# Capped attention: the Q, K and V projections as one fp32r split product per tile of tokens

**Profiler page.** How to read it: one execution, slowest core, us unless ns; L and a number is a source line. 1 busy time by engine, 2 the same in 40 slices (tenths; PEclk the granted TensorE clock), 3 DMA queues, 4 the chain that set the end, 5 groups by cost and what they waited for, 6 DMA issues and landing times. The chain is left out here.

```text
span 3387.1 us, 94408 instructions
## 1 busy us (share of the span) xinstructions
PE 3033.0 (90%) x40200; PEld 2035.0 (60%) x40200; DVE 2548.9 (75%) x3529; ACT 2007.7 (59%) x3086; POOL 2397.4 (71%) x1596
## 2 busy tenths in 40 slices
PE   7899999978989898998988998999769999999899
PEld 3444444447767677777766777677545455555487
DVE  5666666657777777778778777877558988888777
ACT  4555555546666666666666666666547777777522
POOL 5444444459999999999999899989537777777500
PEclk9999999989999999999999999999979999999999
DMA  1000000013223222322322232222200000000001
GB/s 64 6 7 6 6 7 6 6 46 90 57 60 85 76 58 66 91 60 63 91 65 59 65 90 65 66 64 65 52 9 4 4 4 4 4 4 4 4 22 30
DMA packets 88958, 138.33 MB, mean 41 GB/s; under 512 B 19808, under 2 KB 36064, under 8 KB 87776
## 3 DMA queue, kind: packets, MB, share of 16 engines
q1 hardware_dynamic: 88544, 132.31, 14.6%
HBM read 30.53 MB, written 1.05 MB: 9 GB/s over the span
## 5 line engine op out<-in xcount | busy, mean ns | idle before, releaser
L1311 POOL TENSOR_TENSOR b_rn<-b_ss,minus_half 128x16 f32<-128x16 f32 x192 | 561.8, 2926 | 6.1
L510 POOL TENSOR_TENSOR a_prob<-a_prob,a_scale 128x1024 f32<-128x1024 f32 (+1 forms) x192 | 278.2, 1466 | 388.3 <-DVE a_scale L577 206.3
L1299 POOL TENSOR_TENSOR b_t<-b_t 128x1024 f32<-128x1024 f32 x192 | 456.4, 2377 | 116.6 <-DVE b_t L1152 114.8
L1316 POOL TENSOR_TENSOR b_hat<-b_t,b_rn 128x1024 f32<-128x1024 f32 x192 | 365.4, 1903 | 13.8
L1779 ACT ACTIVATE c_prob<-c_psS 128x2048 f32<-128x2048 f32 x128 | 239.9, 1874 | 186.9 <-PE c_psS L1637 105.5
L1814 POOL TENSOR_TENSOR c_acc<-c_acc,c_pairs 128x1024 f32<-128x1024 f32 x96 | 227.7, 2372 | 94.0 <-DVE c_pairs L1885 94.0
L446 ACT ACTIVATE a_prob<-a_psS,a_nmax 128x512 f32<-128x512 f32 (+3 forms) x384 | 219.3, 579 | 114.2 <-DVE a_nmax L551 113.0
L829 PE MATMUL b_psC<-ident,b_hat 128*128 128x128 f32 x1536 | 228.8, 279 | 57.7 <-ACT b_KT L996 23.1
L551 DVE TENSOR_REDUCE a_nmax<-a_psS 128x2 f32<-128x1024 f32 (+1 forms) x193 | 182.8, 947 | 105.7 <-PE a_psS L319 82.8
L1648 PE MATMUL c_psO<-c_prob,c_V 128*64 128x512 f32 x1024 | 248.0, 605 | 0.0
L1782 ACT ACTIVATE c_prob<-c_prob 128x2048 f32<-128x2048 f32 x128 | 244.9, 1914 | 4.0
(11 more groups left out here) (259 smaller groups left out, 8076.7 us busy)
## 6 DMA issues: line engine op xcount, KB each, us to landing
b_win<-b_v SPq DMA_DIRECT2D x576, 128.0 KB
b_win<-b_v SPq DMA_DIRECT2D x384, 64.0 KB
b_w_raw<-in_b_wqkv SPq DMA_DIRECT2D x5, 1536.0 KB, 7.6
b_wo<-in_b_wo SPq DMA_DIRECT2D x6, 512.0 KB, 3.5
e_w_gu<-in_e_gate_up SPq DMA_DIRECT2D x18, 128.0 KB, 2.0
b_w<-in_b_w SPq DMA_DIRECT2D x6, 341.0 KB, 3.3
a_wb<-in_a_wqkv SPq DMA_DIRECT2D x9, 192.0 KB, 2.4
a_wa<-in_a_wqkv SPq DMA_DIRECT2D x9, 192.0 KB, 2.3
```

What stands on the lines that cost most here:

```text
L510: nc.gpsimd.tensor_tensor(prob[:, i % 4, :, c * CH:c * CH + n], prob[:, i % 4, :, c * CH:c * CH + n], spread(scale[:, i % 2, c, :], 2, n), ...
L1299: nc.gpsimd.tensor_tensor(t1[:, x, :], t1[:, x, :], t2[:, x, :], ALU.add).then_inc(pchain, 1)
L1311: nc.gpsimd.tensor_tensor(rn[:, x, :], ss[:, x, :], m.minus_half[:, 0:H], ALU.pow).then_inc(pchain, 1)
L1316: nc.gpsimd.tensor_tensor(hat[:, u, 1 - x, :].rearrange("p (hp e f) -> p e hp f", e=2, f=DH), t1[:, x, :].rearrange("p (e hp f) -> p e hp ...
```

**Timings so far.**

| what | us |
|---|---|
| time, median of 3 runs | 3404.63 (3401.42 to 3405.97) |
| the profiled execution: its own time, its span | 3389.28, 3387.1 |
| the capped attention's slots | from 2515.3 to about 3190 in the trace |
| one half of the batch of one pair, first score to first score | 42.3 while routing is done beside it |
| 660 us of that stage (2526 to 3186): PE, DVE, ACT, POOL busy | 639.55, 577.77, 475.04, 485.99 |
| in these 660 us: DVE idle until PE's projection of Q and K, of V | 53.5, 17.9 |
| in these: ACT's Tanh idle until PE's scores, until DVE's pair addition | 99.5, 67.7 |
| one VectorE lower part out of PSUM, 128x512 (L1863) | 0.75 |
| one V group of four tiles on TensorE, from its start to the next work's (2665.42 to 2666.51) | 1.09 |
| the small norm operation L1874, median of 34 | 0.174 |
| one VectorE copy of 128x512 out of PSUM (L1847, L1853) | 0.69 |

**Task.**

```python
def _L1_attn_ref(tokens, norm_w, Wq, Wkv, Wo, q_gamma, k_gamma):
    x = _rmsnorm(tokens, norm_w)
    q = x @ Wq
    kv = x @ Wkv
    k, v = jnp.split(kv, 2, axis=-1)
    q, k, v = (split(q), split(k), split(v))
    q = _head_rmsnorm(q, q_gamma)
    k = _head_rmsnorm(k, k_gamma)
    sim = jnp.einsum('bhid,bhjd->bhij', q, k)
    sim = jnp.tanh(sim / SOFTCLAMP) * SOFTCLAMP
    sim = sim * DIM_HEAD ** (-0.5)
    attn = jax.nn.softmax(sim, axis=-1)
    out = jnp.einsum('bhij,bhjd->bhid', attn, v)
    ...
    return out @ Wo
```

**Change tried.** The activations `xrT` and the weights `w` of the projection are held as an upper and a lower fp32r part (`xr_hi`, `xr_lo`, `w_hi`, `w_lo`). Each tile of tokens gets one product of 384 columns, Q, K and V side by side, made of three fp32r matmuls, where it had two f32 ones of 256 and 128 columns. All eight tiles of a half are projected in its first two slots, four in each, two before and two after the product with V, and VectorE copies each out with one copy of 384 columns. The first `key_sums` goes from slot 1 to slot 2, in front of the product with V, and the first `project_out` from slot 3 to slot 4. ScalarE makes the upper part of the next weights in slot 4 of a pair's first half, and GpSimd the lower part after its last norm product there. The norm stage in front makes both parts of the activations, ScalarE the upper and VectorE the lower one. `hat` and `pairs` lie in memory that earlier stages used.

```diff
+            act.wait_ge(m.w_in, 16)
+            nc.scalar.activation(m.c_w_hi[:, :], m.c_w[:, :], ACT.Copy).then_inc(w_upper, 1)
             act.wait_ge(in_, 32)
             for c in range(NCH):
                 act.wait_ge(r_ps, c + 1)
-                nc.scalar.activation(m.xrT[:, c * CH:(c + 1) * CH], psN[:, c % 2, :], ACT.Copy, scale=norm_w[:, 0:1])\
-                    .then_inc(r_ready, 1)
+                nc.scalar.activation(m.xr_hi[:, c * CH:(c + 1) * CH], psN[:, c % 2, :], ACT.Copy, scale=norm_w[:, 0:1])\
+                    .then_inc(r_upper, 1)
...
+            pool.wait_ge(w_upper, 1)
+            nc.gpsimd.tensor_tensor(m.c_w_lo[:, :], m.c_w[:, :], m.c_w_hi[:, :], ALU.subtract)
...
+            dve.wait_ge(in_, 32)
+            for c in range(NCH):
+                dve.wait_ge(r_upper, c + 1)
+                v.scalar_tensor_tensor(out=m.xr_lo[:, c * CH:(c + 1) * CH], in0=psN[:, c % 2, :], scalar=norm_w[:, 0:1],
+                                       in1=m.xr_hi[:, c * CH:(c + 1) * CH], op0=ALU.mult, op1=ALU.subtract)\
+                    .then_inc(r_ready, 1)
...
-    USES, FIRST = 14, 10
+    USES, FIRST = 16, 12
+    AHEAD, BEHIND, KSLOT = ((0, 1), (4, 5)), ((2, 3), (6, 7)), 2
...
-        qk = sb("qk", [P, NT, 2 * P])
-        V = sb("V", [P, NT, P])
+        qkv = sb("qkv", [P, NT, 3 * P])
+        qk, V = qkv[:, :, 0:2 * P], qkv[:, :, 2 * P:3 * P]
         sq = sb("sq", [P, 4, 2 * P])
-        hat = sb("hat", [P, 2, 4, 2 * P])
+        hat = m.branchT[:, :].rearrange("p (i t f) -> p i t f", i=2, t=4)
...
-                sp.wait_ge(pp_ps, use(g, 0, 8))
-                sp.dma_start(wo[:, :], d["c_wo"][bass.ds(g, 1)].rearrange("g f d -> (g f) d")).then_inc(wo_in, 16)
-                sp.wait_ge(pp_ps, use(g, 0, 8))
+                if g > 0:
+                    sp.wait_ge(w_split, START + g)
                 sp.dma_start(w[:, :], d["c_wqkv"][bass.ds(g + 1, 1)].rearrange("g d x f -> (g d) (x f)"))\
                     .then_inc(w_in, 16)
+                sp.wait_ge(pp_ps, use(g, 0, 11))
+                sp.dma_start(wo[:, :], d["c_wo"][bass.ds(g, 1)].rearrange("g f d -> (g f) d")).then_inc(wo_in, 16)
...
-            def queries_keys(n, u, b, t2):
+            def project(n, u, b, t):
                 bank(n)
-                for j in range(2):
-                    t = b * TB + 2 * t2 + j
-                    last = nc.tensor.matmul(psP[:, u % 2, j * 2 * P:(j + 1) * 2 * P], m.xrT[:, t * P:(t + 1) * P],
-                                            w[:, 0:2 * P], start=True, stop=True)
-                last.then_inc(pp_ps, 1)
-
-            def values_in(n, u, b, i):
-                bank(n)
-                for j in range(4):
-                    t = b * TB + 4 * i + j
-                    last = nc.tensor.matmul(psP[:, u % 2, j * P:(j + 1) * P], m.xrT[:, t * P:(t + 1) * P],
-                                            w[:, 2 * P:3 * P], start=True, stop=True)
-                last.then_inc(pp_ps, 1)
+                tokens = slice((b * TB + t) * P, (b * TB + t + 1) * P)
+                split_product(nc, psP[:, u % 2, 0:3 * P], m.xr_hi[:, tokens], m.xr_lo[:, tokens], w_hi[:, :], w_lo[:, :])\
+                    .then_inc(pp_ps, 1)
...
+                    if (half, p) == (1, 0):
+                        pe.wait_ge(w_split, START + g + 1)
+                    if p < KSLOT:
+                        for t in AHEAD[p]:
+                            project(use(g, i, t), t, b, t)
+                    elif p == KSLOT:
+                        key_sums(use(g, i, 8), 8, g, 2 * half)
                     elif p == 4:
-                        transposes(use(g, i, 8), 8, groups + 1, 0, 1)
+                        transposes(use(g, i, 9), 9, groups + 1, 0, 1)
                     elif p == 5:
-                        transposes(use(g, i, 9), 9, groups + 1, 0, 0)
+                        transposes(use(g, i, 11), 11, groups + 1, 0, 0)
                     elif p == 6:
-                        transposes(use(g, i, 11), 11, groups + 2, 1, 1)
+                        transposes(use(g, i, 13), 13, groups + 2, 1, 1)
                     elif p == 7:
-                        transposes(use(g, i, 12), 12, groups + 2, 1, 0)
+                        transposes(use(g, i, 14), 14, groups + 2, 1, 0)
                     values(g, i)
-                    if p == 0:
-                        queries_keys(use(g, i, 1), 1, b, 1)
-                    elif p == 1:
-                        key_sums(use(g, i, 3), 3, g, 2 * half)
-                    elif p == 2:
-                        values_in(use(g, i, 5), 5, b, 0)
-                    elif p == 3:
-                        project_out(use(g, i, 7), 7, use(g, i, 3), g, 2 * half)
+                    if p < KSLOT:
+                        for t in BEHIND[p]:
+                            project(use(g, i, t), t, b, t)
+                    elif p == 4:
+                        project_out(use(g, i, 10), 10, use(g, i, 8), g, 2 * half)
                     elif p == 5:
-                        key_sums(use(g, i, 10), 10, g, 2 * half + 1)
+                        key_sums(use(g, i, 12), 12, g, 2 * half + 1)
                     elif p == 7:
-                        project_out(use(g, i, 13), 13, use(g, i, 10), g, 2 * half + 1)
+                        project_out(use(g, i, 15), 15, use(g, i, 12), g, 2 * half + 1)
...
+                    if i == HALF // 2:
+                        act.wait_ge(w_in, START + 16 * (g + 2))
+                        act.wait_ge(pp_ps, use(g, 0, 8))
+                        nc.scalar.activation(w_hi[:, :], w[:, :], ACT.Copy).then_inc(w_upper, 1)
...
-                    squares(use(g, i, 2), b, 0, groups)
+                    squares(use(g, i, 4), b, 0, groups)
                     norms(0, groups)
                     add_keys(g, i + 1)
-                    squares(use(g, i, 5), b, 1, groups + 1)
+                    squares(use(g, i, 8), b, 1, groups + 1)
                     normed(b, 0, groups, use(g, i, 0) - 1)
                     add_keys(g, i + 2)
                     add_keys(g, i + 3)
                     norms(1, groups + 1)
                     normed(b, 1, groups + 1, use(g, i, 0) - 1)
+                    if half == 0:
+                        pool.wait_ge(w_upper, START + g + 1)
+                        nc.gpsimd.tensor_tensor(w_lo[:, :], w[:, :], w_hi[:, :], ALU.subtract).then_inc(w_split, 1)
...
+            def projected(n, u, b, t):
                 dve.wait_ge(pp_ps, n + 1)
-                t = b * TB + 2 * t2
-                v.tensor_copy(qk[:, t:t + 2, :], psP[:, u % 2, :].rearrange("p (t f) -> p t f", f=2 * P))\
-                    .then_inc(pp_out, 1)
-
-            def values_in(n, u, b, i):
-                dve.wait_ge(pp_ps, n + 1)
-                t = b * TB + 4 * i
-                v.tensor_copy(V[:, t:t + 4, :], psP[:, u % 2, :].rearrange("p (t f) -> p t f", f=P)).then_inc(pp_out, 1)
+                v.tensor_copy(qkv[:, b * TB + t, :], psP[:, u % 2, 0:3 * P]).then_inc(pp_out, 1)
...
-                    queries_keys(use(g, i, 0), 0, b, 0)
+                    projected(use(g, i, 0), 0, b, 0)
+                    projected(use(g, i, 1), 1, b, 1)
                     add_pair(g, i)
-                    queries_keys(use(g, i, 1), 1, b, 1)
-                    queries_keys(use(g, i, 2), 2, b, 2)
+                    projected(use(g, i, 2), 2, b, 2)
+                    projected(use(g, i, 3), 3, b, 3)
+                    projected(use(g, i, 4), 4, b, 4)
+                    projected(use(g, i, 5), 5, b, 5)
                     norms(0, groups)
                     add_pair(g, i + 1)
-                    divide(use(g, i, 3), 3, g, 2 * half)
-                    queries_keys(use(g, i, 4), 4, b, 3)
+                    projected(use(g, i, 6), 6, b, 6)
+                    projected(use(g, i, 7), 7, b, 7)
+                    divide(use(g, i, 8), 8, g, 2 * half)
                     add_pair(g, i + 2)
-                    values_in(use(g, i, 5), 5, b, 0)
-                    values_in(use(g, i, 6), 6, b, 1)
                     norms(1, groups + 1)
                     add_pair(g, i + 3)
-                    add_out(use(g, i, 7), 7, 2 * half)
                     if half == 1:
                         dve.wait_ge(factor_done, START + g + 3)
-                    heads_out(use(g, i, 8), 8, b, 0, 1)
+                    heads_out(use(g, i, 9), 9, b, 0, 1)
                     add_pair(g, i + 4)
+                    add_out(use(g, i, 10), 10, 2 * half)
...
```

More of the change, by code:

```diff
@@ L1403, in second_norm @@
         names = ("in_ dchain x_ps stat_done pow_done offset_done xn_ready xr_ready n_ps n_ready r_ps r_ready logits_ps "
-                 "score_done").split()
+                 "score_done r_upper w_upper").split()
         (in_, dchain, x_ps, stat_done, pow_done, offset_done, xn_ready, xr_ready, n_ps, n_ready, r_ps, r_ready, logits_ps,
-         score_done) = map(sem, names)
+         score_done, r_upper, w_upper) = map(sem, names)
```

(64 more changed lines are left out.)

**Effect.** The kernel needs nearly the same time, 0.44% more.

The changed kernel took 3417.62 us (median of 6 runs, 3416.19 to 3423.96) beside 3404.83 us for the kernel before on the same chip (6 runs, 3398.01 to 3408.06). The ratio is 1.0044 with a 95% interval from 1.0032 to 1.0055, so the change made the kernel slower by 0.44%, or 15 us by the ratio. The profiled execution of the changed kernel took 3416.19 us. Lengths of stages are therefore compared, and not the two spans.

A forecast was written before the change was run, and what follows sets the result against it. TensorE was taken to set the pace of slots 0 to 3, VectorE afterwards. From 3404.6 us, 13 us of attention gain and 3 us of norm-stage cost gave 3394.6, predicted as 3395 us, range 3370 to 3413.

The forecast's parts named there:

- the Tanh of block 4 starts about 1 us later: In each half, the reciprocal, now after all eight copies, was to delay the pair addition of block 2 and so this Tanh.
- strongest way to the other side: Block 4's Tanh delayed 1 us each half, nothing giving it back, plus 3 us norm stage: 3424 us; slower had chance 0.20.
- The gain of 0.8 us a half: In the attention, the part of TensorE's 2.2 us a half expected to shorten the kernel, 13 us in all.
- The step that failed: In each half, most of TensorE's 2.2 us was to become idle time, since block 5's Tanh waited 2.76 us anyway.
- another chain: Before block 5's Tanh: block 3's pair addition behind a 2.40 us norm operation; start no earlier than before, GpSimd work unchanged.
- TensorE's saving: In the projections: 6.4 us a half replaced by 4.2 us, some 2.2 us saved, 35 us over 16 halves as ceiling.
- four lower parts of 0.75: In the norm stage, added work of four lower parts, 0.75 us each, was to lengthen its tail by 3 us.

**Why the prediction was wrong: a late reciprocal in front of an addition that was due.**

The prediction was 3395 us, 10 us faster. The kernel became 0.44% slower, 3417.6 us. A half, below, is one half of the batch for one pair of heads. It takes eight slots, one for each block of scores.

**The main cause.** The first key sums of a half moved behind all eight projections, from slot 1 to slot 2. The reciprocal that needs them stands ahead of the pair addition of block 2 on VectorE. It now begins when that addition is almost due, so VectorE first waits 1.8 us for the key sums and then does 4.0 us of reciprocal and division while ScalarE's Tanh of block 4 waits for the addition. In the half compared that Tanh came 20.1 us after the first scores, and 18.3 us in the kernel before. With nothing but the addition put ahead of the division, it came after 17.9 us, a half fell from 42.9 to 41.2 us, and the kernel went from 1.0044 to 0.9982 of the time before, about 21 us (some 15 to 27 by the intervals). That is at least the whole loss.

| kernel | first scores to Tanh of block 4, one half | from there to the next half's first scores | mean of 14 halves |
|---|---|---|---|
| before | 18.3 | 24.4 | 41.9 |
| changed | 20.1 | 23.1 | 42.9 |
| changed, pair addition ahead of the division | 17.9 | 24.2 | 41.2 |
| changed, TensorE's idle time filled | 20.1 | 23.1 | 42.6 |
| new places, f32 product | 22.7 | 23.7 | 46.0 |
| split product at the places of before | 18.0 | 26.4 | 43.9 |

**What was right.** The prediction named this delay, "the Tanh of block 4 starts about 1 us later" (1.8 us in the half shown), and as its strongest way to the other side a loss of 1 us in each half and 3 us in the norm stage. The measured loss in the traces is 1.0 us a half and 4.7 us in the norm stage. The gain of 0.8 us a half that it took for the attention is there too once the addition goes first: 41.9 to 41.2 us.

**The step that failed** is the one that took this delay to cost nothing. The Tanh of block 5 was to wait for another chain anyway, through a small norm operation that took 2.40 us beside GpSimd, and no part of the change was to move that chain, since GpSimd's work was unchanged. The runs showed something else in two places. First, that wait was no fixed bound. In the kernel before, the pair addition of block 3 was held up in all 14 halves, either by the norm operation of 2.4 us or by taking 3.4 us itself, and the Tanh of block 5 came 26.8 to 27.7 us after the first Tanh of the half. In the changed kernel the two operations took 0.63 and 1.21 us in all 14, and it came after 25.8 to 27.4 us. So ScalarE did get its delay back at block 5. Second, and this is what the step left out, the late addition did not cost only ScalarE. TensorE stood idle for 2.3 us, and the Tanh of block 6 came 1.7 us later in the half compared (about 0.2 us in those beside routing where the clock did not fall). VectorE waited 53.8 us over 14 halves for key sums and K transposes, two waits that the kernel before did not list. And GpSimd's norm product, beside the late addition, took 2.88 us for 1.90. With the pair addition first, the two waits were 8.9 and 1.8 us and the product took 1.91 us. Nine halves of the changed kernel take 43.2 to 43.3 us. With the addition first four take 42.1 to 42.2 us, which is the 1.0 us of that product less, and the others 38.7 to 43.5. How the loss divides between that product and VectorE's waits was not tested.

The Trainium skill, "Trainium Architecture — The Big Picture", section "What this means for kernel authors", says that VectorE and GpSimd share a pair of ports under an exclusive lock. The traces fit this: an operation with a median of 0.174 us took 2.40 us while GpSimd's addition of 2.37 us ran, and the norm product grew by 1.0 us beside a VectorE addition. How the two engines meet is set by when each starts, and the change moved that.

**TensorE's saving was mis-sized.** The prediction scaled a 512-column pass of 0.23 us to 0.175 us for 384 columns, 4.2 us for the eight tiles. The passes do start 0.17 to 0.18 us apart where they follow one another, as it said. But two tiles together take 1.25 us from start to start and not 1.05: behind other work the second pass starts 0.27 to 0.29 us after the first, and the next piece of work 0.26 to 0.27 us after the last pass. So eight tiles take 5.0 us, and the saving is 1.4 us a half and not 2.2.

**The norm stage was mis-sized.** The prediction took 3 us, four lower parts of 0.75. The stage grew from 29.8 to 34.5 us. The lower parts hold back the transposes that reuse their banks, TensorE waits 1.9 us, and the clock, at 0.50 since the idle time ahead of the stage's first transposes, does not come back to 1.00 for the router's 32 products, as it did for most of them in the kernel before. They take 6.85 us for 4.46. Without the lower parts the stage took 29.9 us.

**The half clock costs the attention little.** Behind 2.3 us of idle time the granted clock fell in 8 of 14 halves, at most to 2.9 us for a block of scores that takes 1.6. The Trainium skill, "TensorE: Matmul & The Clock Gate", section "HAM oscillation — how this bites in real kernels", describes such falls behind longer pauses, and counts half of the throttled time as lost. A fall behind a pause is what the trace shows, but already behind 2.3 us, and the price does not hold for the kernel. By that rule the 27 us at half clock in seven pairs would cost 14 us, an estimate. With the idle time filled by useless products the clock stayed at 1.00, and the seven pairs took 597.0 us for 600.6.

**What stays open.** How much of the 1.0 us belongs to the output projection in slot 4 is not settled: with it put back to slot 3, a half took 42.4 us in the trace, while the timed difference (1.0032 against 1.0044) lies within the intervals. The traces of the two kernels give a loss of some 20 us (16 in the attention, 4.7 in the norm stage) and the timed ratio 15 us (11 to 19); the profiled execution of before was shorter than its timed ones, and no profile says where those spend more.

**What to carry to other kernels.**

When work is pulled ahead on one engine, look at what it pushes back, and at what stands behind that on the in-order queue of the next engine: here a 4 us reciprocal came to stand between a finished Exp and a waiting Tanh, and exchanging it with a 1.2 us addition that was ready first made a loss of 0.44% into a gain of 0.18%. Do not count a delay as absorbed because one engine gets it back at another wait: ask what the late operation holds up on every engine, and whether the wait is itself a meeting of two engines that the change can move. And when a product is widened to take in a third output, check who waited for the first two alone.

**What was not expected of the hardware.**

The same idle time of 2.3 us in front of the same scores brought TensorE to half clock in 8 of 14 halves and not in the other 6, although it had been busy almost without a gap in the slots before. With an idle time of 1.2 us (the output projection back in slot 3) it kept full clock behind it in all 14, and with 3.9 us (the f32 product at the new places) it fell in all 14. Filling the 2.3 us with 1.9 us of products kept it at full clock without making the kernel faster. A reciprocal of 128x512 out of PSUM takes 3.36 us, where a copy of the same shape takes 0.69 us. And a VectorE operation on 128x16 elements took 0.17, 0.6 or 2.40 us, the long ones beside work of GpSimd.
